# Cross attention with a routed second attention: the place of two score units and of the turned maxima

## The chip, the cores and the metric

The kernel runs on one core of a Trainium2 chip. The metric is the device time of one execution in microseconds (us), as the median of several runs. One further execution is profiled; times inside a step come from that one.

## What is computed

Two layers over `x` of 128 batches x 64 tokens x 128 features, with a context of the same shape. Layer 0 is cross attention with ReLU projections, layer 1 self attention whose four projections are each a full matrix plus two of eight experts of rank 16, picked per batch by a small gate:

```python
qp = relu(layernorm(x) @ Wq.T); kp = relu(ctx @ Wk.T); vp = relu(ctx @ Wv.T)
E = 8 ** -0.5 * einsum('bqhd,bkhd->bhqk', qh, kh)          # 16 heads of 8
x = x + einsum('bhqk,bkhd->bqhd', softmax(E), vh)
z = layernorm(x)                                            # layer 1
gates, idx = top2(softmax gate of mean over tokens of z)
p(z) = z @ Wm.T + sum_k gates[k] * (((z @ V[idx_k].T) * S[idx_k]) @ U[idx_k].T) + b   # for q, k, v, o
x = x + o(softmax(q k.T) v)
```

## The kernel before

The batches are cut into 16 chunks of 8 batches (4 pairs, 512 tokens). Each chunk passes both layers, so there are 32 chunk numbers n: 0 to 15 are layer 0, 16 to 31 layer 1. `STEPS` is a software pipeline of 32 steps written out by hand for every engine. In step g the attention of chunk `a` = g is finished, and for later chunks other stages run: `t` (`turned`) = g + 1, `m` and `v` = g + 2, `p` (`prep`) = g + 3, `ahead` = g + 4, `stat` = g + 5, and `d` (`done`) = g - 1. Each engine has one instruction stream and takes its instructions in the order in which the code writes them; a `wait_ge` holds up all that stands behind it on that engine.

Scores are computed twice. The first product, `scores(c, unit)` (eight units of eight matmuls, line 1083), gives scores in PSUM from which VectorE takes the row maxima, `maxima(c, unit)` (line 778). The two PSUM banks `s1` alternate, so unit u waits until the maximum of unit u - 2 is taken:

```python
if after(c.n * 8 + (unit - 1)):
    pe.wait_ge(max_ok, c.n * 8 + (unit - 1))
```

`max_parts(c)` (lines 786 to 793) splits the negated maxima into three bf16 parts, `maxT(c)` on TensorE turns them (line 1090) into the first columns of bank `s1[0]`, `maxT(c)` on ScalarE copies them to `mxT` (line 618), and `shift_in(c)` on SP's queue moves them by two DMAs into extra rows of the stacked queries (line 351). `scores(c, 0)` also waits for `mT_ok`, the copy of the chunk before, as it writes the same bank. The second product, `shifted(c, n)` (line 1103), then contracts over these rows too and gives scores less their maximum; `exps` (ScalarE, line 633), `times_values` (line 1117), the copy `products` (line 640), `turn` (line 1126) and `divide` (lines 799 and 808) follow. `shifted(a, 0)` needs the chunk's shift rows, `shifted(a, n)` the exponentials of unit n - 2, and `turn(a, 0)` the copied products.

Between these stand the projections of chunk `p`. Layer 0: `turn_ctx`, `turn_x`, `cross_keys` (line 987), `cross_queries` (line 991), with ScalarE's copies `ctx_turned` (line 554), `x_turned`, `first_part` (line 581), VectorE's `rest` (line 756), POOL's `low_part`, then `put_k`, `put_q`, `get_k`, `get_q` on SP's queue through DRAM. Layer 1: `query_ranks` (line 1012), `key_ranks` (line 1018), VectorE's `gate_rank` (line 771), `project` (lines 1022, 1023). VectorE has also the statistics of two layer norms (`ahead_stats`, `result_stats`) in layer 0, `pool_tokens` (line 740) and `values` in layer 1 (line 820). The gate runs twice, in steps 11 and 12 and in 18 and 19, and its scales hold up `turn(a, 0)` of steps 12 and 19.

Before the change, chunk n's units 0 to 5 stand in step n - 2 and units 6 and 7 in step n - 1; `max_parts` follows there, `maxT` stands behind `shifted(a, 5)`, right in front of `turn(a, 0)` and `scores(m, 0)`.

Of the kernel before, what the change touches and what calls it, by code (L numbers as in the profile page):

```python
# [47 lines left out]
def after(value):  # L48

    return value > 0  # L50


def xattn_ffn_kernel(nc, x, ctx_in, wq, wk, wv, gw1, gb1, gw2, gb2,
# [33 lines left out]
    with ExitStack() as st:  # L87
# [154 lines left out]
        def _(sp):  # L242
# [60 lines left out]
            def put_k(c):  # L303
                sp.wait_ge(k_lo, c.n + 1)
                if after(c.n - 1):
                    old = Chunk(c.n - 2)
                    sp.wait_ge(d_kget[old.r], old.w * 32 + 32)
                slots = kpd[c.k].rearrange("h d s t -> (h d) s t")
                sp.dma_start(slots[:, 0:3, :], kpart[c.k][:]).then_inc(d_kput[c.k], 16)
                sp.dma_start(slots[:, 3, :], kpart[c.k][:, 0, :]).then_inc(d_kput[c.k], 16)  # L310
                sp.dma_start(slots[:, 4:6, :], kpart[c.k][:, 0:2, :]).then_inc(d_kput[c.k], 16)
# [71 lines left out]
            for s in STEPS:  # L383
                if of(s.ahead, 0):
                    load_ctx(s.ahead)
                if of(s.ahead, 1):
                    load_cT(s.ahead)
                if of(s.far, 0):
                    load_x(s.far)
                if of(s.prep, 0):  # L390
                    put_k(s.prep)
                if of(s.prep, 1):
                    put_q(s.prep)
                if s.turned is not None:
                    shift_in(s.turned)
                if of(s.prep, 0):
                    put_q(s.prep)
                if of(s.prep, 1):
                    put_k(s.prep)
                if of(s.prep, 0):  # L400
                    get_k(s.prep)
                    get_q(s.prep)
                if of(s.prep, 1):
                    get_q(s.prep)
                    get_k(s.prep)
                if of(s.done, 0):
                    store_z(s.done)
                if of(s.done, 1):
                    store(s.done)
# [119 lines left out]
        def _(act):  # L529
# [133 lines left out]
            for s in STEPS:  # L663
                a, p, d, t, v = s.att, s.prep, s.done, s.turned, s.val
                exps(a, 0)
                if of(p, 0):
                    ctx_turned(p)
                exps(a, 1)
                if of(p, 0):
                    x_turned(p)  # L670
                if s.gate_end is not None:
                    gate_exp(s.gate_end)
                if of(s.ahead, 0):
                    ahead_apply(s.ahead, range(0, 2))
                if of(p, 0):
                    first_part(p, "k")
                exps(a, 2, 3)
                if s.gate is not None:
                    gate_hidden(s.gate)
                if s.g == 8:  # L680
                    act.wait_ge(d_vec, 11 * 16)
                    nc.scalar.mul(qbs_c[:], qb_c[:], SCALE).then_inc(w_done, 1)
                if p is not None:
                    first_part(p, "q")
                if of(p, 1):
                    first_part(p, "k")
                products(a, 0)
                exps(a, 4)
                if t is not None:
                    maxT(t)  # L690
                exps(a, 5)
                if of(s.ahead, 0):
                    ahead_apply(s.ahead, range(2, NP))
                if of(d, 1):
                    att_turned(d)
                if of(d, 0):
                    result_apply(d)
                exps(a, 6, 7)
                if of(d, 0):
                    z_turned(d)  # L700
                products(a, 1)
                if of(v, 0):
                    values(v)
# [3 lines left out]
        def _(dve):  # L707
# [182 lines left out]
            for s in STEPS:  # L890
                a, m, p, d, t, v = s.att, s.mxc, s.prep, s.done, s.turned, s.val
                if s.g == 0:
                    rest(p, "k")
                    rest(p, "q")
                    for u in range(6):
                        maxima(t, u)
                if of(p, 1):
                    gate_rank(p, "q", pa[1])
                if t is not None:
                    maxima(t, 6)  # L900
                    maxima(t, 7)
                if of(p, 1):
                    gate_rank(p, "k", pa[0])
                if t is not None:
                    max_parts(t)
                if s.gate_end is not None:
                    gate_weights(s.gate_end)
                if p is not None and s.g > 0:
                    rest(p, "kq"[p.layer])
                if of(d, 0):  # L910
                    result_stats(d)
                if p is not None and s.g > 0:
                    rest(p, "qk"[p.layer])
                if s.gate_end is not None:
                    gate_scales(s.gate_end)
                if of(s.stat, 0):
                    ahead_stats(s.stat)
                divide(a, 0)
                if m is not None:
                    maxima(m, 0)  # L920
                    maxima(m, 1)
                if of(v, 1):
                    gate_rank(v, "v", pa[0])
                if of(d, 1):
                    gate_rank(d, "o", pa[1])
                if m is not None:
                    maxima(m, 2)
                    maxima(m, 3)
                if s.gate is not None:
                    gate_logits(s.gate)  # L930
                if of(v, 1):
                    values(v)
                if of(d, 0):
                    pool_tokens(d)
                if m is not None:
                    maxima(m, 4)
                    maxima(m, 5)
                if of(d, 1):
                    result(d)
                divide(a, 1)  # L940
            gate_rank(LAST, "o", pa[1])
            result(LAST)

        @block.tensor
        def _(pe):
# [224 lines left out]
            for s in STEPS:  # L1170
# [7 lines left out]
                    turn_x(p)  # L1178
                if of(p, 1):
                    query_ranks(p)  # L1180
                if t is not None and s.g > 0:
                    scores(t, 6)
                    scores(t, 7)
                if of(p, 0):
                    cross_keys(p)
                if of(p, 1):
# [2 lines left out]
                shifted(a, 3)  # L1189
                times_values(a, 0)  # L1190
                times_values(a, 1)
                if s.gate is not None:
                    gate_hidden(s.gate, a)
                if of(p, 0):
# [10 lines left out]
                        scores(t, u)  # L1205
                shifted(a, 4)
                shifted(a, 5)
                if t is not None:
                    maxT(t)
                if s.gate is not None:  # L1210
                    pe.wait_ge(g_act, 1 + 2 * s.gate)
# [34 lines left out]
                if s.gate is not None:  # L1246
                    pe.wait_ge(g_dve, 1 + 15 * s.gate)
                turn(a, 1)
            turn_att(LAST, None)
            output_ranks(LAST)  # L1250
            output(LAST)
# [28 lines left out]
```

## Time and profile before

| | |
|---|---|
| median of 3 runs | 655.08 us |
| the runs | 654.9 to 660.47 us |
| the profiled execution | 651.91 us, span 650.2 us |
| granted TensorE clock, mean | 0.974 |
| TensorE busy | 93% of the span |
| VectorE, ScalarE, GpSimd busy | 72%, 50%, 32% |

The span is the profiled part of one execution, which with what lies around it took 651.91 us. PE is TensorE's matmuls, PEld its weight loads, DVE VectorE, ACT ScalarE, POOL GpSimd, SP the engine that issues most DMAs. The ends of matmuls are modelled and overlap the starts of the next, so starts say more than lengths.

### The profile page before, as it was taken

How to read it: one execution, taken by the hardware profiler on the slowest of the kernel's cores; microseconds unless marked ns; L12 is line 12 of the kernel's file. 1: busy time of each engine (PE TensorE's matmuls, PEld its weight loads, DVE VectorE, ACT ScalarE, POOL GpSimd, SP SyncE). 2: the span in 40 equal slices, each digit the busy share in tenths (PEclk: the TensorE clock that was granted, in tenths of full speed). 3: DMA queues.
4: the chain of work that ended last, by engine and by line, in shares of the span. 5: the costliest groups of instructions: out<-in, count | busy, mean ns of one | idle time of the engine just before them, and what ended most of it. 6: DMA issues, size and time to landing. Idle time of an engine off the chain costs nothing.

```text
span 650.2 us, 23583 instructions
## 1 busy us (share of the span) xinstructions
PE 602.8 (93%) x9754; PEld 435.3 (67%) x9754; DVE 471.2 (72%) x1253; ACT 327.6 (50%) x655; POOL 209.2 (32%) x323
## 2 busy tenths in 40 slices
PE   5628999999999999999999999999999999999995
PEld 2416777777777776666667667667766776676784
DVE  4835888888888887778777777576757666675753
ACT  4614788778888876645443332342333233323351
POOL 6422455554445533333212211220222022112010
PEclk9957999999999998999999999999999999999999
DMA  7994789989999887575687458546844774476111
GB/s 185 257 268 126 185 232 241 238 230 247 232 234 243 226 223 198 161 181 150 180 208 176 131 109 206 145 117 153 195 144 101 183 173 136 106 190 157 39 38 33
DMA packets 131511, 113.43 MB, mean 174 GB/s; under 512 B 17805, under 2 KB 113997, under 8 KB 128333
## 3 DMA queue, kind: packets, MB, share of 16 engines
q1 hardware_dynamic: 131206, 111.88, 67.6%
q8 instruction: 77, 1.26, 0.9%
q14 instruction: 30, 0.24, 0.1%
q10 hardware_dynamic: 198, 0.05, 0.1%
HBM read 64.05 MB, written 46.14 MB: 169 GB/s over the span
## 4 chain that ended last, share of the span: by engine, by line
PE 80%; DVE 5%; issue 5%; ACT 4%; DMA 3%; SPq 1%; POOL 1%; ACTq 0%; DVEq 0%
PE ps_s L1083 19%; PE ps_av L1117 10%; PE ps_s L1103 8%; PE ps_a L1022 5%; PE ps_a L1023 4%; PE ps_av L1126 3%; PE ps_a L1051 3%; PE ps_a L1066 3%; PE ps_a L1018 3%; PE ps_a L1012 2%; PE ps_a L1045 2%; PE ps_a L1030 2%; PE ps_a L1052 2%; PE ps_a L1067 2%; PE ps_a L987 2%
## 5 line engine op out<-in xcount | busy, mean ns | idle before, releaser
L633 ACT ACTIVATE prob<-ps_s 128x512 f32<-128x512 f32 x256 | 144.2, 598 | 113.7 <-PE ps_s L1103 112.4
L778 DVE TENSOR_REDUCE mx<-ps_s 128x8 f32<-128x512 f32 x256 | 164.9, 687 | 10.6 <-PE ps_s L1083 7.2
L1083 PE MATMUL ps_s<-kbd,qst 96*64 96x128 bf16 x2048 | 143.6, 294 | 12.1 <-ACT mxT L618 7.7
L1083 PEld LDWEIGHTS ps_s<-kbd,qst 96*64 96x64 bf16 x2048 | 104.3, 124 | 54.9 <-issue 37.3
L1103 PEld LDWEIGHTS ps_s<-qst,kbd 102*128 102x128 bf16 x2048 | 85.9, 117 | 44.1 <-issue 39.1
L1103 PE MATMUL ps_s<-qst,kbd 102*128 102x64 bf16 x2048 | 91.9, 199 | 11.2 <-DMA qst<-mxT 10.7
L453 POOL CAST qpart<-q_rest 128x512 bf16<-128x512 f32 x32 | 19.5, 610 | 226.7 <-DVE q_rest L756 226.7
L1117 PEld LDWEIGHTS ps_av<-prob,vbd 128*18 128x18 f32 x4096 | 60.3, 98 | 35.4 <-issue 21.1
L1117 PE MATMUL ps_av<-prob,vbd 128*18 128x64 f32 x4096 | 82.1, 221 | 0.5 <-issue 0.3
L808 DVE TENSOR_TENSOR att<-ps_av,rden 64x128 f32<-64x128 f32 x256 | 73.9, 289 | 4.8
L640 ACT COPY av_sb<-ps_av 128x512 f32<-128x512 f32 x64 | 37.5, 586 | 64.4 <-PE ps_av L1117 64.0
L490 POOL TENSOR_TENSOR x<-x,att 128x256 f32<-128x256 f32 x32 | 23.4, 730 | 89.9 <-DVE att L808 89.9
L820 DVE TENSOR_TENSOR vbd<-ps_a,vb_bc 64x512 f32<-64x512 f32 x32 | 22.1, 689 | 38.5 <-PE ps_av L1117 38.3
L1126 PE MATMUL ps_av<-ident,av_sb 128*128 128x128 f32 x256 | 41.8, 287 | 2.9 <-DVE sg_o L869 2.9
L455 POOL TENSOR_TENSOR qpart<-q_rest,qpart 128x512 bf16<-128x512 f32 x32 | 37.3, 1164 | 2.6
L455 POOL TENSOR_TENSOR kpart<-k_rest,kpart 128x512 bf16<-128x512 f32 x32 | 37.2, 1161 | 2.6
L756 DVE SCALAR_TENSOR_TENSOR q_rest<-ps_a,qbs_c,qpart 128x256 f32<-128x256 f32 x32 | 14.0, 479 | 29.8 <-ACT qpart L581 29.8
L453 POOL CAST kpart<-k_rest 128x512 bf16<-128x512 f32 x32 | 19.5, 611 | 48.3 <-DVE k_rest L756 48.3
L1022 PE MATMUL ps_a<-cT,wT 128*128 128x512 f32 x64 | 34.3, 618 | 0.0
L498 POOL TENSOR_TENSOR z<-x,ob_bc 128x512 f32<-128x512 f32 x16 | 20.4, 1273 | 43.0 <-DVE ctx_sb L832 43.0
L1126 PEld LDWEIGHTS ps_av<-ident,av_sb 128*128 128x128 f32 x256 | 28.2, 143 | 8.8 <-issue 3.5
L1023 PE MATMUL ps_a<-xn,wT 128*128 128x512 f32 x64 | 32.7, 592 | 0.0
(125 smaller groups left out, 910.6 us busy)
## 6 DMA issues: line engine op xcount, KB each, us to landing
kbd<-k_parts_dram SPq DMA_DIRECT2D x64, 384.0 KB, 6.8
qst<-q_parts_dram SPq DMA_DIRECT2D x96, 256.0 KB, 5.5
k_parts_dram<-kpart SPq DMA_DIRECT2D x32, 384.0 KB, 2.6
q_parts_dram<-qpart SPq DMA_DIRECT2D x32, 384.0 KB, 3.2
k_parts_dram<-kpart SPq DMA_DIRECT2D x32, 256.0 KB, 2.8
x<-in_x_dram SPq DMA_DIRECT2D x16, 256.0 KB, 6.4
ctx_sb<-in_ctx_dram SPq DMA_DIRECT2D x16, 256.0 KB, 6.4
k_parts_dram<-kpart SPq DMA_DIRECT2D x32, 128.0 KB, 2.7
```

The source lines that it names most:

```text
L453: nc.gpsimd.tensor_copy(part[c.k][:, order[0], :], rest[:]).then_inc(mid, 1)
L455: nc.gpsimd.tensor_tensor(part[c.k][:, order[1], :], rest[:], part[c.k][:, order[0], :], ALU.subtract).then_inc(lo, 1)
L633: nc.scalar.activation(prob[n % 4].rearrange("p h t -> p (h t)"), s2[n % 2][:], ACT.Exp).then_inc(exp_ok, 1)
L640: nc.scalar.copy(av_sb[couple][:], av[0][:]).then_inc(av_ok, 1)
L778: nc.vector.tensor_reduce(mx[:].rearrange("q b (g j p) -> q g j b p", g=4, p=2)[:, g, :, :, couple], s1[unit % 2][:].rearrange("q (j b k) ...
L808: last = nc.vector.tensor_tensor(att[c.k][S * b:S * b + S, 2 * couple:2 * couple + 2, :].rearrange("q p (s e c d) -> q (p s) e c d", s=2, ...
L1022: nc.tensor.matmul(bank[:], W(p + "W"), cT[c.r][:], start=True, stop=False)
L1023: nc.tensor.matmul(bank[:], W(p + "U"), xvs[p][:], start=False, stop=True).then_inc(done, 1)
L1083: last = nc.tensor.matmul(s1[unit % 2][S * a:S * a + S, 128 * j:128 * j + 128], qst[c.r][0:ROWS, h, p, :], kbd[c.r][0:ROWS, h, :, p], star ...
L1103: last = nc.tensor.matmul(s2[n % 2][:, S * j:S * j + S], kbd[c.r][:, h, :, p], qst[c.r][:, h, p, :], start=True, stop=True)
L1117: last = nc.tensor.matmul(av[0][32 * (h % 4):32 * (h % 4) + 2 * VW, 256 * (p % 2) + S * g:256 * (p % 2) + S * g + S], vbd[c.k][:, p, h, :] ...
L1126: last = nc.tensor.transpose(av[1][:, 128 * s:128 * s + 128], av_sb[couple][:, 128 * s:128 * s + 128], ident[:])
```

## The change

Units 6 and 7 of a chunk move from the middle of step n - 1 to the end of step n - 2, behind `turn(a, 1)` on TensorE and behind `divide(a, 1)` on VectorE. In every step but 0, `max_parts` is VectorE's first work, TensorE's `maxT` stands behind `times_values(a, 1)`, that is behind the second product `shifted(a, 3)` and ahead of the query projections, and ScalarE's copy behind `exps(a, 2, 3)`. On SP's queue `shift_in` goes ahead of layer 1's `put_q`; in layer 0 its place does not change.

```diff
--- before.py
+++ after.py
@@ -389,10 +389,10 @@
                     load_x(s.far)
                 if of(s.prep, 0):
                     put_k(s.prep)
+                if s.turned is not None:
+                    shift_in(s.turned)
                 if of(s.prep, 1):
                     put_q(s.prep)
-                if s.turned is not None:
-                    shift_in(s.turned)
                 if of(s.prep, 0):
                     put_q(s.prep)
                 if of(s.prep, 1):
@@ -675,6 +675,8 @@
                 if of(p, 0):
                     first_part(p, "k")
                 exps(a, 2, 3)
+                if t is not None and s.g > 0:
+                    maxT(t)
                 if s.gate is not None:
                     gate_hidden(s.gate)
                 if s.g == 8:
@@ -686,7 +688,7 @@
                     first_part(p, "k")
                 products(a, 0)
                 exps(a, 4)
-                if t is not None:
+                if s.g == 0:
                     maxT(t)
                 exps(a, 5)
                 if of(s.ahead, 0):
@@ -892,17 +894,13 @@
                 if s.g == 0:
                     rest(p, "k")
                     rest(p, "q")
-                    for u in range(6):
+                    for u in range(8):
                         maxima(t, u)
+                if t is not None:
+                    max_parts(t)
                 if of(p, 1):
                     gate_rank(p, "q", pa[1])
-                if t is not None:
-                    maxima(t, 6)
-                    maxima(t, 7)
-                if of(p, 1):
                     gate_rank(p, "k", pa[0])
-                if t is not None:
-                    max_parts(t)
                 if s.gate_end is not None:
                     gate_weights(s.gate_end)
                 if p is not None and s.g > 0:
@@ -938,6 +936,9 @@
                 if of(d, 1):
                     result(d)
                 divide(a, 1)
+                if m is not None:
+                    maxima(m, 6)
+                    maxima(m, 7)
             gate_rank(LAST, "o", pa[1])
             result(LAST)
 
@@ -1178,9 +1179,6 @@
                     turn_x(p)
                 if of(p, 1):
                     query_ranks(p)
-                if t is not None and s.g > 0:
-                    scores(t, 6)
-                    scores(t, 7)
                 if of(p, 0):
                     cross_keys(p)
                 if of(p, 1):
@@ -1189,6 +1187,8 @@
                 shifted(a, 3)
                 times_values(a, 0)
                 times_values(a, 1)
+                if t is not None and s.g > 0:
+                    maxT(t)
                 if s.gate is not None:
                     gate_hidden(s.gate, a)
                 if of(p, 0):
@@ -1205,7 +1205,7 @@
                         scores(t, u)
                 shifted(a, 4)
                 shifted(a, 5)
-                if t is not None:
+                if s.g == 0:
                     maxT(t)
                 if s.gate is not None:
                     pe.wait_ge(g_act, 1 + 2 * s.gate)
@@ -1246,6 +1246,9 @@
                 if s.gate is not None:
                     pe.wait_ge(g_dve, 1 + 15 * s.gate)
                 turn(a, 1)
+                if m is not None:
+                    scores(m, 6)
+                    scores(m, 7)
             turn_att(LAST, None)
             output_ranks(LAST)
             output(LAST)
```

## Rows read from the trace of the kernel before

**Rows 1.** The page, its first part: busy us, share of the span, instructions of TensorE.

```profile
PE 602.8 (93%) x9754; PEld 435.3 (67%) x9754; DVE 471.2 (72%) x1253; ACT 327.6 (50%) x655; POOL 209.2 (32%) x323
```

**Rows 2.** What TensorE waited for: us in total, times, longest us.

```profile
PE ps_s L1083 <- ACT mxT L618: 7.7, 26, 0.3
...
PE ps_av L1126 <- DVE sg_o L869: 2.9, 2, 1.6
```

**Rows 3.** Busy us by stretch: length, PE, PEld, DVE, ACT, POOL, PEclk, DMA share, GB/s.

```profile
87.31:102.46 15.15, 14.85 (x292) 11.24 (x291) 13.15 (x44) 12.53 (x27) 8.05 (x14) 1.00 0.88 233
249.00:252.00 3.00, 3.00 (x37) 2.48 (x37) 1.74 (x6) 1.90 (x5) 2.51 (x6) 0.51 0.69 250
513.09:535.30 22.21, 21.91 (x321) 15.40 (x318) 15.19 (x34) 7.55 (x14) 4.73 (x5) 1.00 0.64 158
```

**Rows 4.** Timeline of TensorE, a step of layer 0: start, us, engine, line, operation.

```profile
86.82 0.65 PE L1126 MATMUL ps_av<-ident,av_sb 128*128 128x128 f32 x4
87.31 0.69 PE L1103 MATMUL ps_s<-qst,kbd 102*128 102x64 bf16 x16
...
88.84 1.10 PE L1083 MATMUL ps_s<-kbd,qst 96*64 96x128 bf16 x16
89.88 1.12 PE L987 MATMUL ps_a<-cT,wT 128*128 128x512 f32 x2
...
94.42 0.66 PE L1126 MATMUL ps_av<-ident,av_sb 128*128 128x128 f32 x4
95.38 1.10 PE L1083 MATMUL ps_s<-kbd,qst 96*64 96x128 bf16 x16 [0.30 <-ACT mxT L618]
...
98.04 1.23 PE L1083 MATMUL ps_s<-kbd,qst 96*64 96x128 bf16 x16
```

**Rows 5.** Timeline of ScalarE in the same step.

```profile
88.51 0.59 ACT L554 COPY cT<-ps_a 128x512 f32<-128x512 f32 x1
...
91.04 0.60 ACT L581 ACTIVATE kpart<-ps_a 128x512 bf16<-128x512 f32 x1 [0.20 <-PE ps_a L987]
...
93.78 0.59 ACT L640 COPY av_sb<-ps_av 128x512 f32<-128x512 f32 x1
```

**Rows 6.** Timeline of VectorE in the same step.

```profile
89.52 1.29 DVE L778 TENSOR_REDUCE mx<-ps_s 128x8 f32<-128x512 f32 x2 [0.21 <-PE ps_s L1083]
...
91.71 0.75 DVE L756 SCALAR_TENSOR_TENSOR k_rest<-ps_a,kpart 128x256 f32<-128x256 f32 x2
...
93.80 0.76 DVE L756 SCALAR_TENSOR_TENSOR q_rest<-ps_a,qpart 128x256 f32<-128x256 f32 x2
...
97.29 1.29 DVE L778 TENSOR_REDUCE mx<-ps_s 128x8 f32<-128x512 f32 x2
```

**Rows 7.** Timeline of TensorE, a step of layer 1.

```profile
490.44 0.60 PE L1126 MATMUL ps_av<-ident,av_sb 128*128 128x128 f32 x4
...
495.69 1.13 PE L1022 MATMUL ps_a<-cT,wT 128*128 128x512 f32 x2
```

**Rows 8.** Timeline of VectorE in the same step.

```profile
492.85 0.69 DVE L771 TENSOR_TENSOR xn<-ps_a,sg_q 128x512 f32<-128x512 f32 x1
```

**Rows 9.** Timeline of VectorE at the seam of the layers.

```profile
295.46 1.29 DVE L778 TENSOR_REDUCE mx<-ps_s 128x8 f32<-128x512 f32 x2
...
298.28 0.69 DVE L771 TENSOR_TENSOR xn<-ps_a,sg_q 128x512 f32<-128x512 f32 x1
```

**Rows 10.** Timeline of TensorE at the same place.

```profile
294.14 0.66 PE L1126 MATMUL ps_av<-ident,av_sb 128*128 128x128 f32 x4
...
299.53 1.12 PE L1022 MATMUL ps_a<-cT,wT 128*128 128x512 f32 x2
```

**Rows 11.** Timeline of TensorE, step 30.

```profile
618.75 0.69 PE L1103 MATMUL ps_s<-qst,kbd 102*128 102x64 bf16 x16
...
623.21 0.61 PE L1126 MATMUL ps_av<-ident,av_sb 128*128 128x128 f32 x4
```

**Rows 12.** DMA issues: tiles, queue, count, KB each, median us to landing.

```profile
qst<-q_parts_dram SPq DMA_DIRECT2D x96, 256.0 KB, 5.5
```

## Prediction of the time after the change

> **What bounds the kernel now.** I read the page first: TensorE is 93% busy [rows 1]. That looks like a kernel bound by TensorE alone, so the second view is what TensorE waits for. It waits 26 times, at most 0.3 us, for ScalarE's copy of the turned maxima, 7.7 us in all [rows 2]. That is the wait the change is about: `maxT` stands right in front of `turn(a, 0)` and `scores(m, 0)`, and the score unit may not write its PSUM bank before `mxT` has been copied out.
>
> An idle column understates such a wait, since the tail of one matmul hides the front of it. So I read starts, not ends, in the timeline of TensorE. Call T the start of `turn(a, 1)`, which closes a step, and S the start of `shifted(a, 0)`, which opens the next. In the step of layer 0 shown, T = 86.82 and S = 87.31: four transposes take 0.49 us start to start when nothing waits. The same four transposes in front of `scores(m, 0)` take 95.38 - 94.42 = 0.96 us [rows 4]. The wait costs 0.47 us a step, not 0.30. The Trainium skill (Perfetto Trace Analysis, Identifying the Most-Contended Engine) says that matmul busy time is a poor measure because the matmuls are pipelined; the starts agree. By the idle column the whole wait is worth 7.7 us, by the starts 27 x 0.47 = 12.7 us.
>
> The third view is each engine by stretch: in this step VectorE is busy 13.15 of 15.15 us and the DMA engines 0.88; in a step of layer 1 it is 15.19 of 22.21 [rows 3]. So in layer 0 VectorE has 2 us free per step. Its timeline shows where: from the maxima of units 6 and 7 at 89.52 to the maxima of the next step's chunk at 97.29 it runs with hardly a gap [rows 6]. In layer 0 TensorE and VectorE are balanced; in layer 1 TensorE alone binds.
>
> **What the change does.** Per chunk nothing is added or taken away: same matmuls, maxima, copies, DMAs. Three things move. (a) `scores(m, 6)` and `(m, 7)` (8 matmuls each, 1.03 us the pair) go from between `shifted(a, 1)` and `shifted(a, 2)` to behind `turn(a, 1)`, one step earlier, with their two maxima behind `divide(a, 1)`. (b) `max_parts`, `maxT` and the copy go ahead of the step's projections. (c) In layer 1 `shift_in` goes ahead of `put_q`.
>
> (c) costs nothing: the projections feed `put_q`, and `maxT` now stands ahead of them, so the two small DMAs find their data sooner than `put_q` does, and `get_q`, `get_k` behind them wait for `put_q` anyway. In layer 0 `shift_in` keeps its place behind `put_k`, and has half a step to land.
>
> (b) frees the 0.47 us. It gives back little at its old place: `turn(a, 0)` waits there for the copy of the products. That copy starts at 93.78 and takes 0.59, ending at 94.37, and the transposes start at 94.42 [rows 4, 5]; so `maxT` lay in a wait. At its new place its two bf16 transposes cost TensorE about 0.11 us a step, my estimate; four fp32 transposes take 0.49, so the bounds are 0 and 0.25.
>
> (a) is the costly part, and I work it out by stage.
>
> **Layer 0 with all its side work, steps 1 to 10.** The new S is T + 0.49 + 1.04 for the pair (88.84 to 89.88 [rows 4]) + 0.05 because unit 7 must wait for the maximum of unit 5: S = T + 1.58 where it was T + 0.49. ScalarE's row of work after S is `exps 0`, the copy of the turned context, `exps 1`, the copy of x, two normalisations, `first_part(k)`. It hangs on S, not on T. `first_part(k)` started at 91.04 = S + 3.73 after 0.20 us of waiting for `cross_keys` [rows 5]. Cross_keys now comes sooner after S, so that wait goes, and ScalarE itself sets S + 3.45. It ends 0.60 later at S + 4.05 = T + 5.63. `rest(k)` on VectorE started at 91.71 = T + 4.89 [rows 6], so it is 0.74 late. From there VectorE is a chain: `rest(k)` to `rest(q)` 2.09 us, of which some 0.2 was waiting; `rest(q)`, two statistics, `divide(a, 0)` to the maximum of unit 0, 97.29 - 93.80 = 3.49; and `scores(m, 2)` starts 98.04 - 97.29 = 0.75 after that maximum starts, since it takes over its bank. New: T + 5.63 + 1.89 + 3.49 + 0.75 = T + 11.76. Before: 98.04 - 86.82 = T + 11.22. Everything behind (3.93 us to the next T) is TensorE's own. So a step costs +0.54 us.
>
> TensorE's own path is shorter than that. Behind the transposes of x it now finds `cross_keys`, whose context copy ends at 88.51 + 0.59 = S + 1.79 while TensorE is there at 88.84 - 87.31 = S + 1.53: a stall of 0.31 that the pair of score units used to cover. From `cross_keys` to `turn(a, 0)` it took 94.42 - 89.88 = 4.54. With `maxT` it now reaches `turn(a, 0)` at S + 1.84 + 4.54 + 0.11 = S + 6.49 = T + 8.07 against 94.42 - 86.82 = T + 7.60, +0.47, and then saves 0.47. TensorE breaks even, and VectorE decides: 10 x 0.54 = **+5.4 us**. Bounds: 0 if VectorE's chain has slack that I don't see, +0.8 a step if `first_part(k)` also comes late. Step 11 lacks the second statistics and step 12 waits for the gate: **-0.2** together.
>
> **Steps 13 to 30, projections of layer 1.** The step shown starts at T = 490.44 and its first projection at 495.69 = T + 5.25 [rows 7]. TensorE would reach it at T + 5.23 in the new order (the pair moved, two long matmuls now next to each other without the switch, some 0.15 saved, `maxT` 0.11 added). But the projection needs `gate_rank(q)`, which now stands behind both maxima and `max_parts`. It started right behind the divisions at 492.85 = T + 2.41 and takes 0.69 [rows 8]; the two maxima and `max_parts` in front of it take 91.71 - 89.52 = 2.19 [rows 6], so it ends at T + 5.29. So +0.07, then -0.49 at `scores(m, 0)`: -0.42 a step, ten steps: **-4.2**; steps 13 and 14, with statistics in front: **-0.6**; step 19, which waits for the gate's scales and not for `mxT`: 0.
>
> **Steps 14 to 16, the seam.** Here VectorE writes layer 1's values and still sums layer 0's tokens before the maxima of units 4 and 5. These start at 295.46 [rows 9], 1.32 us after T = 294.14 [rows 10]. The moved `scores(m, 6)` wants to start at T + 0.49 and may only at 295.46 + 0.64 + 0.05 = T + 2.01, unit 7 at T + 2.65. `gate_rank(q)`, which started at 298.28 = T + 4.14 [rows 9], goes 2.19 back and ends at T + 7.02, and the projection, at 299.53 = T + 5.39 before [rows 10], starts at T + 7.07: +1.68 - 0.49 = +1.2, three times: **+3.6**. What is queued behind the waiting score unit is all of TensorE. Bounds +0.8 and +1.7 each.
>
> **Steps 29 and 30.** No projections fill the step. From 618.75 to 623.21, 4.46 us, TensorE had the pair of units as cover for the exponentials [rows 11]. Without it `shifted(a, 2)` waits for the first exponential, and `maxT` finds `max_parts` only about 3.2 us after S, which puts `turn(a, 0)` at S + 4.67. The pair's 1.03 is paid elsewhere, so +1.24 for each, less 0.42 where scores follow: **+2.0**.
>
> **Sum.** 5.4 - 0.2 - 4.2 - 0.6 + 3.6 + 2.0 = +6.0 us, on the profiled execution's span of 650.2 us (its time 651.91), 0.9%. I add 0.6 for DMA: `get_q` takes 5.5 us to land [rows 12], POOL hands over its parts 0.6 to 0.7 us later in a step, and in about one step in three it landed just before `scores(m, 0)` asked; VectorE's lateness hides most of this. The profiled execution lies 0.5% below the median of the runs, 655.08; on that median 6.6 us give 661.7.
>
> **Rivals.**
> 1. TensorE decides alone (the reading of [rows 1]). Then layer 0 has only its path, and if the context copy is not late either, each step saves 0.3 to 0.45: 27 x 0.38 = -10, and 645. For it: 93%. Against: the chain of [rows 6], and the seam's score unit, whose wait is a plain condition in the code. It decides if `rest(k)` starts within 4.9 us of T in layer 0. A weaker form, with layer 0 even, the seam and the end as I say: 0.0 + 3.6 + 2.0 - 5.0 = +0.6, about 655. The Trainium skill (same page and section) says to take the engine of highest occupancy as the most contended, which here would point at this rival.
> 2. More stalls than I count: the query parts land late. With VectorE and POOL 0.6 later each step and DMA engines 0.88 busy, `scores(m, 0)` waits 0.5 us more in ten steps, +5: 667. Against: VectorE's chain hides up to 0.5 of it.
> 3. The clock. TensorE waits twice for the gate's scales, at most 1.6 us [rows 2], and after the first of these, from 249 to 252 us, the granted clock was 0.51 [rows 3], the level of 1.2 GHz. The seam's three waits are 1.5 us each. If each is followed by such 3 us, 3 x 1.5 us more: 666. Against: they are a little shorter.
>
> **How the numbers follow.** Forecast 0.52 (its own range 658 to 665), weak form of rival 1 0.20, its strong form 0.06, rivals 2 and 3 together 0.22. The range from 654 to 668 leaves out the strong form and the ends of the rest. About 1% is what a measurement of this kernel can tell from no change, 6.55 us, and the forecast lies on that border. Faster by over 1%: 0.05. Within 1%: the weak form, and half of the forecast, 0.45. Slower: the other half and rivals 2 and 3, 0.50.
>
> **What would show it.** In the profile after: no wait for `mxT` in front of `scores(m, 0)`, transposes there 0.5 us start to start; layer 0's period 15.7 instead of 15.15, with `scores(m, 2)` waiting for the maximum of unit 0; layer 1's period 21.8 instead of 22.2; three waits of 1.5 us for maxima behind `turn(a, 1)` near 294, 314 and 334 us; last two steps 1 us longer. I am wrong if the period of layer 0 stays at 15.15 or falls.

## The result: 1.3% slower, and where the time is

| | before | after |
|---|---|---|
| median | 656.08 us (4 runs) | 665.07 us (4 runs) |
| range | 654.9 to 660.47 | 661.73 to 666.24 |
| profiled execution | 651.91, span 650.2 | 665.42, span 663.7 |
| TensorE busy | 602.8 us, 93% | 610.2 us, 92% |

The ratio is 1.0129, with a 95% interval from 1.0092 to 1.0166. I had said 661.7 us in a range from 654 to 668.

The two profiled executions lie 13.5 us apart, the medians 9.0; the single executions after the change spread over 4.5 us. I read the places from the profiles and the size of the whole from the medians.

First what TensorE waited for after the change:

```profile
PE ps_s L1084 <- DVE mx L780: 8.6, 16, 1.4
...
PE ps_a L988 <- ACT cT L554: 2.9, 12, 0.2
```

The 26 waits for the copied maxima [rows 2] are gone, as the change does what it says. In their place stand waits for VectorE's maxima (8.6 us in 16 waits, where the profile before had 2.5 us in 7) and 12 waits for the copied context, where it had none.

**A step of layer 0.** TensorE's timeline of the step that answers to [rows 4]; T is now 87.03, S 88.66:

```profile
87.03 0.66 PE L1127 MATMUL ps_av<-ident,av_sb 128*128 128x128 f32 x4
87.62 1.11 PE L1084 MATMUL ps_s<-kbd,qst 96*64 96x128 bf16 x16
88.66 0.72 PE L1104 MATMUL ps_s<-qst,kbd 102*128 102x64 bf16 x16
...
90.52 1.12 PE L988 MATMUL ps_a<-cT,wT 128*128 128x512 f32 x2 [0.24 <-ACT cT L554]
...
95.18 0.66 PE L1127 MATMUL ps_av<-ident,av_sb 128*128 128x128 f32 x4
95.77 1.10 PE L1084 MATMUL ps_s<-kbd,qst 96*64 96x128 bf16 x16
...
98.85 1.23 PE L1084 MATMUL ps_s<-kbd,qst 96*64 96x128 bf16 x16 [0.36 <-DVE mx L780]
```

`scores(m, 0)` follows its transposes after 0.59 us where it took 0.96. But `scores(m, 2)` starts at T + 11.82, not T + 11.22, and the row names VectorE's maximum as what it waited for. VectorE in the same step, beside [rows 6]:

```profile
92.73 0.76 DVE L758 SCALAR_TENSOR_TENSOR k_rest<-ps_a,kpart 128x256 f32<-128x256 f32 x2 [0.91 <-ACT kpart L581]
...
94.65 0.72 DVE L758 SCALAR_TENSOR_TENSOR q_rest<-ps_a,qpart 128x256 f32<-128x256 f32 x2
...
98.10 2.72 DVE L780 TENSOR_REDUCE mx<-ps_s 128x8 f32<-128x512 f32 x4
```

VectorE sat idle 0.91 us in front of `rest(k)`, waiting for ScalarE, and was then late for the rest of the chain. I read this idle time as the price of the pair of score units that now stands ahead of S: S is at T + 1.63, where it was at T + 0.49, and ScalarE's next exponential needs what TensorE does from S on.

**The seam.** TensorE at the end of step 14, beside [rows 10], and the granted clock around it (columns as in [rows 3]):

```profile
298.81 0.66 PE L1127 MATMUL ps_av<-ident,av_sb 128*128 128x128 f32 x4
300.87 1.23 PE L1084 MATMUL ps_s<-kbd,qst 96*64 96x128 bf16 x16 [1.41 <-DVE mx L780]
302.04 0.72 PE L1104 MATMUL ps_s<-qst,kbd 102*128 102x64 bf16 x16
302.60 1.91 PE L1013 MATMUL ps_a<-cT,wT 128*128 128x512 f32 x2
304.30 1.91 PE L1019 MATMUL ps_a<-cT,wT 128*128 128x512 f32 x2
...
307.42 1.08 PE L1023 MATMUL ps_a<-cT,wT 128*128 128x512 f32 x2
```

```profile
298.80:302.00 3.20, 1.79 (x22) 1.13 (x20) 3.10 (x6) 0.00 (x0) 0.00 (x0) 1.00 0.64 178
302.00:306.50 4.50, 4.50 (x35) 2.20 (x34) 3.86 (x11) 1.08 (x2) 0.73 (x1) 0.62 1.05 227
321.00:326.00 5.00, 3.59 (x43) 2.55 (x38) 4.82 (x12) 0.93 (x2) 0.65 (x1) 0.72 0.91 217
343.00:351.00 8.00, 6.59 (x80) 3.84 (x83) 7.25 (x17) 1.68 (x4) 0.00 (x0) 0.79 0.98 196
```

The moved unit waits 1.41 us for VectorE. Right behind that, `query_ranks` and `key_ranks` take 1.70 us each, start to start, where 0.86 to 0.96 is usual: the clock is at the level of 1.2 GHz for most of 302 to 306.5 (0.62 in the mean). The same follows the two other waits.

By stage, from the starts of the transposes that close each step (all differences of starts from the two timelines):

| steps | period before | period after | difference | my term |
|---|---|---|---|---|
| 1 to 10 | 15.15, one 15.48 | 15.74, two of 16.05 and 16.14 | +6.3 | +5.4 |
| 11, 12 | 16.08, 17.45 | 16.24, 16.43 | -0.9 | -0.2 |
| 13, 14 | 17.66, 19.42 | 17.46, 19.27 | -0.4 | -0.6 |
| 15 to 17 | 19.56, 19.56, 22.33 | 22.36, 21.69, 25.07 | +7.7 | +3.6 |
| 18, 19 | 22.71, 23.29 | 22.64, 23.38 | 0.0 | -0.4 |
| 20 to 28 | 22.21 | 21.92 | -2.6 | -3.8 |
| 29, 30 | 16.80, 10.58 | 17.96, 13.19 | +3.8 | +2.0 |

The waits at the ends of steps 14 to 16 show in the periods 15 to 17. The work ahead of step 1 gives the remaining -0.4.

### The profile page after: what moved, and what is told of

The parts are those of the page before. It is cut to its first block, busy times and chain, and to the rows that moved or that the text cites. A ratio compares the mean times of both kernels' runs of the same rounds, so it can differ in the third digit from the quotient of the medians.

```text
span 663.7 us, 23583 instructions
## 1 busy us (share of the span) xinstructions
PE 610.2 (92%) x9754; PEld 434.8 (66%) x9754; DVE 472.5 (71%) x1253; ACT 329.0 (50%) x655; POOL 209.2 (32%) x323
## 4 chain that ended last, share of the span: by engine, by line
PE 72%; DVE 12%; ACT 5%; DMA 3%; issue 3%; DVEq 1%; SPq 1%; POOL 1%; ACTq 0%; POOLq 0%
PE ps_s L1084 17%; PE ps_av L1118 9%; PE ps_s L1104 7%; PE ps_a L1023 5%; PE ps_av L1127 4%; PE ps_a L1024 4%; PE ps_a L1052 3%; PE ps_a L1067 3%; DVE mx L780 3%; PE ps_a L1013 3%; PE ps_a L1046 2%; PE ps_a L1019 2%; PE ps_a L1053 2%; PE ps_a L1031 2%; PE ps_a L1068 2%
## 5 line engine op out<-in xcount | busy, mean ns | idle before, releaser
L633 ACT ACTIVATE prob<-ps_s 128x512 f32<-128x512 f32 x256 | 140.4, 597 | 137.0 <-PE ps_s L1104 136.8
L1084 PEld LDWEIGHTS ps_s<-kbd,qst 96*64 96x64 bf16 x2048 | 101.8, 123 | 46.0 <-issue 19.4
L1104 PEld LDWEIGHTS ps_s<-qst,kbd 102*128 102x128 bf16 x2048 | 84.2, 118 | 54.8 <-issue 46.2
L1104 PE MATMUL ps_s<-qst,kbd 102*128 102x64 bf16 x2048 | 93.5, 200 | 14.0 <-DMA qst<-mxT 11.6
L801 DVE RECIPROCAL rden<-ps_av 128x32 f32<-128x32 f32 x64 | 22.3, 348 | 14.8 <-PE ps_av L1127 14.6
```

The costliest lines, as they stand in the source:

```text
L633: nc.scalar.activation(prob[n % 4].rearrange("p h t -> p (h t)"), s2[n % 2][:], ACT.Exp).then_inc(exp_ok, 1)
L1084: last = nc.tensor.matmul(s1[unit % 2][S * a:S * a + S, 128 * j:128 * j + 128], qst[c.r][0:ROWS, h, p, :], kbd[c.r][0:ROWS, h, :, p], star ...
L1104: last = nc.tensor.matmul(s2[n % 2][:, S * j:S * j + S], kbd[c.r][:, h, :, p], qst[c.r][:, h, p, :], start=True, stop=True)
```

## The experiments

**1. The score units alone.** `maxT` on TensorE and its copy on ScalarE return to their old places. ScalarE's lines are shown; TensorE's are the same, behind `times_values(a, 1)` and behind `shifted(a, 5)`.

```diff
                 exps(a, 2, 3)
-                if t is not None and s.g > 0:
-                    maxT(t)
...
                 exps(a, 4)
-                if s.g == 0:
+                if t is not None:
                     maxT(t)
```

> The changed kernel, but TensorE's maxT and ScalarE's copy stay at their old places (behind shifted 5 and behind exps 4). Only the score units 6 and 7, their maxima and max_parts are moved. Theory: the moved units are the whole loss, and the moved maxT only gives back. So this is slower than the changed kernel: scores(m, 0) waits 0.95 us start to start behind the transposes again, layer 0's period stays near 15.74 us because VectorE sets it, layer 1's rises from 21.92 to 22.1 to 22.3. About 668 us, ratio 1.015 to 1.022. Rival: the earlier maxT and its copy are what costs (they stand ahead of the projections); then the time returns to that of the kernel before, 656 us, and layer 0's period to 15.15.

Measured: 669.9 us, ratio 1.0239 (1.0181 to 1.0298). Layer 0's period is 15.73, layer 1's 22.29. The view of this kernel's waits of TensorE has the wait for the copy again:

```profile
PE ps_s L1082 <- ACT mxT L618: 7.9, 27, 0.3
PE ps_s L1082 <- DVE mx L778: 6.2, 10, 1.4
```

So the moved units are the loss, and the moved `maxT` gives back 0.37 us a step in layer 1 (22.29 to 21.92) and nothing in layer 0, where VectorE sets the period. At the end it costs: steps 29 and 30 take 17.45 and 11.19 here, 17.96 and 13.19 in the changed kernel. The ratio is a little above what I expected, and the steps don't explain that: steps 1 to 30 are 1.8 us longer than in the changed kernel's profile, the span 5.8 us, the rest of it ahead of step 1 and behind the last step.

**2. `maxT` alone.** The kernel before, with `maxT` at the changed kernel's place and the units at their old one. TensorE's lines; ScalarE's copy moves likewise.

```diff
                 times_values(a, 1)
+                if t is not None and s.g > 0:
+                    maxT(t)
...
                 shifted(a, 5)
-                if t is not None:
+                if s.g == 0:
                     maxT(t)
```

> The kernel before, with only TensorE's maxT moved behind times_values 1 and ScalarE's copy behind exps 3; units 6 and 7 stay in the middle of the step. Theory: in layer 0 max_parts ends at T + 5.0, just ahead of maxT's new place at T + 5.2, and VectorE's chain sets the period, which stays at 15.15 to 15.25; in layer 1 max_parts ends 0.6 us after maxT is reached, so that a new wait eats the 0.36 us saved at scores(m, 0): period 22.2 to 22.5. About 655 to 660 us, ratio 0.998 to 1.006. Rival, TensorE alone decides: 0.36 us less in each of 28 steps, 646 us.

Measured: 671.66 us, ratio 1.0269 (1.0198 to 1.0341), a clear miss. Layer 0 is as expected (15.25) and layer 1 near it (22.55), but I had not followed the seam and the last steps. The view of this kernel's waits of TensorE, then `maxT` at the end of step 14 in its timeline, and the granted clock behind it in the view by stretch:

```profile
PE ps_s L1092 <- DVE mxp L795: 18.3, 20, 2.1
```

```profile
302.58 0.31 PE L1092 MATMUL ps_s<-identb,mxp 128*96 128x128 bf16 x2 [2.06 <-DVE mxp L795]
```

```profile
302.00:308.00 6.00, 5.42 (x10) 2.13 (x10) 2.30 (x12) 1.05 (x2) 0.90 (x2) 0.72 0.07 23
```

`maxT` stands where VectorE has not finished `max_parts`: 20 waits, 18.3 us, the longest at the seam (2.06 us, three times, with the granted clock at 0.72 behind the first and the third and 1.00 behind the second; periods 15 to 17: 23.13, 21.43, 25.91). Steps 29 and 30 take 17.94 and 13.33, with a wait of 1.4 us for `max_parts` in each. The two halves of the change need one another: only with the units moved ahead is `max_parts` ready when `maxT` asks in layer 1.

**3. The wait taken away by itself.** The kernel before; TensorE turns the maxima ahead of `shifted(a, 4)`, where it would wait for the copied products anyway, and ScalarE copies them ahead of `exps(a, 4)`.

```diff
-                exps(a, 4)
                 if t is not None:
                     maxT(t)
+                exps(a, 4)
...
+                if t is not None and s.g > 0:
+                    maxT(t)
                 shifted(a, 4)
                 shifted(a, 5)
-                if t is not None:
+                if s.g == 0:
                     maxT(t)
```

> The kernel before, with maxT placed ahead of shifted 4 on TensorE, where turn(a, 0) waits for the copied products anyway, and ScalarE's copy ahead of exps 4. Nothing else moves, units 6 and 7 neither. The wait for the copy in front of scores(m, 0) goes. Theory of two bounds: layer 1, bound by TensorE, 0.36 us less per step (22.21 to 21.85), layer 0, bound by VectorE's chain, no change (15.15); some 6 us less, 650 us, ratio 0.988 to 0.993. Rival, TensorE alone decides in both layers: 0.36 less in each of 29 steps, 645 us, and layer 0's period 14.8.

Measured: 648.77 us, ratio 0.9917 (0.9881 to 0.9953). Layer 1's period is 21.84 (from 22.21), layer 0's stays at 15.15, though `scores(m, 0)` starts 0.37 us sooner there too. The timeline of this kernel's TensorE in layer 0 shows where that goes:

```profile
95.97 0.66 PE L1126 MATMUL ps_av<-ident,av_sb 128*128 128x128 f32 x4
96.56 1.10 PE L1083 MATMUL ps_s<-kbd,qst 96*64 96x128 bf16 x16
...
99.60 1.23 PE L1083 MATMUL ps_s<-kbd,qst 96*64 96x128 bf16 x16 [0.32 <-DVE mx L778]
```

`scores(m, 0)` starts 0.59 after the transposes, and `scores(m, 2)` then waits 0.32 us for VectorE's maximum. In layer 0 the kernel before was bound by both engines at once. This kernel has the gain that the change was after, without moving the score units. Part of it goes again in steps 29 and 30 (16.98 and 11.13, from 16.80 and 10.58). The medians carry the gain, not the two profiles: the profiled executions took 652.01 us here and 651.91 before the change, and that one lies 4.2 us below the median of its kernel. The same kernel, measured a second time:

> The kernel before with maxT ahead of shifted 4 and the copy ahead of exps 4, once more in more rounds, beside the form with POOL's other order. If layer 1's 0.36 us a step is the whole gain, the ratio is 0.989 to 0.993 again, and layer 0's period 15.15.

Measured: 650.93 us, ratio 0.991 (0.9875 to 0.9944); layer 0's period 15.15 in most steps, layer 1's 21.84.

**4. VectorE's chain.** The changed kernel, with the second statistics out of the chain.

```diff
-                if of(s.stat, 0):
-                    ahead_stats(s.stat)
                 divide(a, 0)
...
                     maxima(m, 3)
+                if of(s.stat, 0):
+                    ahead_stats(s.stat)
```

> The changed kernel, with VectorE's second statistics (ahead_stats, 1.15 us a step in layer 0) moved from ahead of divide(a, 0) to behind the maxima of units 2 and 3. Same work, other order. Theory: VectorE's chain from rest(k) to the maximum of unit 0 makes scores(m, 2) wait in layer 0; taken out of the chain, the period falls from 15.74 to TensorE's own 15.3, ten steps, 4 us less: 660 us, ratio 1.005 to 1.009. Rival: TensorE's stall for the context copy and its own work make the 15.74; then nothing changes, ratio 1.013.

Measured: 663.63 us, ratio 1.0144 (1.008 to 1.0208): the ratio is not the one I expected, and the time can't tell this kernel from the changed one. The profile can. Layer 0's period is 15.49 in eight of ten steps (one 15.61, one 16.10), from 15.74. The timeline of its TensorE:

```profile
99.14 1.14 PE L1065 MATMUL ps_a<-wT,cT 128*128 128x128 f32 x8
100.21 1.11 PE L1084 MATMUL ps_s<-kbd,qst 96*64 96x128 bf16 x16
...
104.01 0.66 PE L1127 MATMUL ps_av<-ident,av_sb 128*128 128x128 f32 x4
104.76 1.23 PE L1084 MATMUL ps_s<-kbd,qst 96*64 96x128 bf16 x16
```

`scores(m, 2)` now waits for nothing, 1.07 us behind the values. Of the 0.42 us won there, 0.16 goes again at `scores(m, 6)`, which starts 0.75 instead of 0.59 behind its transposes, because the statistics now stand in front of the maximum that it needs. So VectorE's chain was what held layer 0 at 15.74. What holds it at 15.49 is the subject of experiment 9.

**5. The seam undone.** The changed kernel with chunks 16, 17 and 18 at the old places. The other places (`maxT` on both engines, the maxima and `max_parts` on VectorE) are guarded in the same way.

```diff
+        OLD = (16, 17, 18)
...
-                if m is not None:
+                if m is not None and m.n not in OLD:
                     scores(m, 6)
                     scores(m, 7)
...
                     query_ranks(p)
+                if t is not None and t.n in OLD:
+                    scores(t, 6)
+                    scores(t, 7)
```

> The changed kernel, with units 6 and 7, max_parts and maxT of the three chunks 16, 17 and 18 alone back at their old places, so that steps 14 to 16 don't end with the moved units. Theory: behind turn(a, 1) of steps 14, 15 and 16 they wait 1.4 us for VectorE, which writes layer 1's values and sums layer 0's tokens first, and the granted clock falls after each of the three waits. Undone there, the periods of steps 15, 16 and 17 (22.36, 21.69, 25.07) return to those of the kernel before (19.56, 19.56, 22.33) and the granted clock stays at 1.00: 7 to 8 us less than the changed kernel, ratio 1.000 to 1.003. Rival: only the wait itself is lost and the clock falls for another reason; then 3.5 us less, ratio 1.007.

Measured: 658.58 us, ratio 1.0031 (1.0004 to 1.0057). Periods 15 to 17 are 19.55, 19.56, 22.33, those of before, and the clock holds. By stretch, this kernel's 300 to 320 us:

```profile
300.00:320.00 20.00, 19.70 (x315) 13.59 (x313) 15.92 (x42) 9.08 (x18) 6.51 (x10) 1.00 0.58 166
320.00:340.00 20.00, 19.70 (x311) 13.55 (x308) 15.92 (x41) 9.45 (x19) 5.83 (x9) 1.00 0.74 190
340.00:360.00 20.00, 19.70 (x289) 12.94 (x288) 14.74 (x33) 7.20 (x14) 4.73 (x5) 1.00 0.70 175
```

From 1.0129 to 1.0031 is 6.4 us by the ratios and 7.7 in the profile. How much of it is the wait and how much the clock, experiment 4 tells, which has the same three waits. In its profiled execution the clock fell behind the first (0.70 from 302 to 307 us) and held behind the other two. TensorE's waits there, and the stretches around them:

```profile
322.37 1.23 PE L1084 MATMUL ps_s<-kbd,qst 96*64 96x128 bf16 x16 [1.40 <-DVE mx L780]
...
343.24 1.24 PE L1084 MATMUL ps_s<-kbd,qst 96*64 96x128 bf16 x16 [1.41 <-DVE mx L780]
```

```profile
320.00:325.00 5.00, 3.60 (x46) 2.25 (x41) 4.82 (x11) 0.97 (x3) 0.51 (x1) 1.00 0.90 225
342.00:350.00 8.00, 6.76 (x90) 4.12 (x91) 6.50 (x16) 2.54 (x5) 0.00 (x0) 1.00 0.93 191
```

Its periods 15 to 17 are 22.35, 20.86 and 23.63 (experiment 6: 22.24, 20.86, 23.66). With the clock held, a step with the wait costs 20.86 - 19.56 = 1.30 us and 23.63 - 22.33 = 1.30 us, some 3.9 us for the three. The other 3.8 of the changed kernel's 7.7 us went with the clock, and that part differs from one profiled execution to another.

The third move, `shift_in` ahead of `put_q`, had no experiment of its own. It stayed in experiment 5, where the periods 15 to 17 are those of before to 0.01 us, so it costs nothing there.

**6. The end undone.** The kernel of experiment 5 with other chunks at the old places.

```diff
-        OLD = (16, 17, 18)
+        OLD = (30, 31)
```

> The changed kernel, with units 6 and 7, max_parts and maxT of chunks 30 and 31 alone at their old places. Theory: in the last two steps with turned maxima no projection covers the exponentials and max_parts, and the moved units were that cover. Periods of steps 29 and 30 (17.96, 13.19) return to 16.8 and 10.58: 3.8 us less than the changed kernel, ratio 1.006 to 1.009. Rival: the loss there is the clock's, at random; then one of the two periods stays long, under 2 us less.

Measured: 660.87 us, ratio 1.0086 (1.0051 to 1.0121); periods 29 and 30 are 16.82 and 10.57, as before the change. This undoes all the moved pieces at once. Experiments 1 and 2 tell them apart: with the units alone moved the two steps take 17.45 and 11.19, with `maxT` alone 17.94 and 13.33. So the pair's missing cover is some 0.6 us in each step, and the early `maxT`, which waits for `max_parts`, costs about as much again: 17.96 - 17.45 = 0.5 us in step 29, and in step 30, with the clock held as in experiment 5, 12.07 - 11.19 = 0.9 us.

**7. Both sides of the balance.** The kernel of experiment 3 with the statistics of experiment 4.

```diff
-                if of(s.stat, 0):
-                    ahead_stats(s.stat)
                 divide(a, 0)
...
                     maxima(m, 3)
+                if of(s.stat, 0):
+                    ahead_stats(s.stat)
```

> The kernel before, with maxT ahead of shifted 4 and its copy ahead of exps 4 (as in the run that gave 0.9917), and with ahead_stats behind the maxima of units 2 and 3. Units 6 and 7 keep their old place. Theory of two bounds: in layer 0 the saved 0.36 us came to nothing because VectorE's chain set the 15.15; with the statistics out of the chain the period falls to 14.8 to 14.9, ten steps, 3 us less than that run: ratio 0.984 to 0.989. Rival: layer 0 is held by something else (ScalarE, DMA); then the period stays at 15.15 and the ratio at 0.992.

Measured: 649.6 us, ratio 0.989 (0.9835 to 0.9945). The two bounds are as said: five undisturbed steps of layer 0 fall to 14.62 to 14.73, lower than expected. But the mean of the ten is 15.16, which is what the rival said, since a third limit appears in the view of its TensorE's waits:

```profile
PE ps_s L1083 <- DMA qst<-q_parts_dram: 4.3, 4, 1.5
```

In some steps the query parts land too late (period 16.95 at worst). By time it can't be told from experiment 3.

**8. The repairs together.** The changed kernel with the seam and the end undone, and the statistics late as in experiment 4.

```diff
+        OLD = (16, 17, 18, 30, 31)
```

> The changed kernel with the three repairs together: chunks 16, 17, 18, 30 and 31 at the old places, ahead_stats behind the maxima of units 2 and 3. Theory: what is left of the change is, in layer 0, TensorE's own stall for the context copy and maxT's issue, 0.34 us in ten steps, and in layer 1 a gain of 0.29 in nine: some 13 to 14 us less than the changed kernel and near the kernel before, ratio 0.994 to 1.002. If the parts don't add up, the ratio stays above 1.003.

Measured: 655.67 us, ratio 0.9974 (0.9944 to 1.0003). The parts add up: periods 15 to 17 are 19.56, 19.56 and 22.35, and 29 and 30 are 16.80 and 10.58, as before the change. Layer 0 takes 15.48 to 15.54 in six of ten steps and 15.86 to 16.45 in the other four, where the kernel before has 15.15; layer 1 has 21.93 for 22.21. What the two make together can't be told from nothing.

**9. Cover for the context copy.** The kernel of 8, the two turns ahead of `shifted(a, 0)` in layer 0; ScalarE copies the context ahead of its first exponential and x ahead of its second.

```diff
+                if of(p, 0):
+                    turn_ctx(p)
+                    turn_x(p)
                 shifted(a, 0)
                 shifted(a, 1)
-                if of(p, 0):
-                    turn_ctx(p)
-                    turn_x(p)
```

> The repaired form of the changed kernel (chunks 16, 17, 18, 30, 31 at the old places, ahead_stats behind the maxima of units 2 and 3), and in layer 0 the turns of context and x ahead of shifted 0, with ScalarE's copies ahead of exps 0 and 1. Theory: of the 0.34 us by which layer 0's period (15.49) still exceeds 15.15, 0.31 is TensorE waiting in front of cross_keys for the copied context, which the moved units used to cover; with shifted 0 and 1 as cover it goes, cross_keys waits for nothing, and the period is 15.1 to 15.2: 3 to 4 us less than the repaired form, ratio 0.989 to 0.994. Rival: the period is VectorE's or ScalarE's after all and stays at 15.4 to 15.5, ratio 0.997.

Measured: 654.49 us, ratio 0.9987 (0.996 to 1.0015): my theory falls, the rival holds. The period stays at 15.43 to 15.59 in eight of ten steps, with two of 16.09 and 16.22. The wait for the context is gone and another stands where there was none. The timeline of this kernel's TensorE:

```profile
90.64 0.42 PE L1111 MATMUL ps_s<-qst,kbd 102*128 102x64 bf16 x8
91.26 0.45 PE L1111 MATMUL ps_s<-qst,kbd 102*128 102x64 bf16 x8 [0.20 <-ACT prob L634]
```

`shifted(a, 3)` now waits for the exponential that ScalarE does later for it. So the limit is not the one copy. I take it to be ScalarE's row of work behind S, where whichever item TensorE needs first, the other is late; no run shortened that row, so this is not shown.

**10. POOL's order.** The kernel of 7, with `result_rstd` behind the low part of q on POOL, so that the query parts leave sooner.

```diff
-                if of(s.done, 0):
-                    result_rstd(s.done)
                 if s.prep is not None:
                     low_part(s.prep, "qk"[s.prep.layer])
+                if of(s.done, 0):
+                    result_rstd(s.done)
```

> The run with both the early copy and the later statistics on the kernel before (0.989), with POOL's result_rstd (four small operations, 1.8 us) moved behind the low part of q. There layer 0's undisturbed period was 14.64, but four of ten steps waited up to 1.2 us and more for the query parts to land. Theory: the query parts leave POOL 1.8 us sooner, so put_q and get_q are sooner and those waits go; all ten steps near 14.64 to 14.9, 4 to 5 us less, ratio 0.980 to 0.985. Rival: the late rstd makes turn_z wait for ScalarE's normalised z, a new wait in each step, and the ratio stays at 0.99 or rises.

Measured: 655.26 us, ratio 0.9978 (0.9954 to 1.0003). The waits for the query parts are gone, and the rival's wait is there. Of the view of this kernel's waits of TensorE, from 72 to 232 us:

```profile
PE ps_a L999 <- ACT z L600: 5.6, 8, 0.7
```

`turn_z` waits up to 0.7 us for the normalised z, and layer 0's period is 15.55 to 15.57 in nine of ten steps, one 15.99.

## Why the prediction held, and which of its terms were off

**The direction and the main mechanism held.** Layer 0: I had `scores(m, 2)` at T + 11.76 and it came at T + 11.82; the context stall at 0.31, and `turn_x` to `cross_keys` took 0.84 instead of 0.53; `first_part(k)` at S + 3.45 against 92.10 - 88.66 = 3.44 (the rows that I gave make it 3.73 - 0.20 = 3.53); `rest(k)` at T + 5.63 against 92.73 - 87.03 = 5.70. The period was 15.74, not 15.69; that and two longer steps, whose cause is open, make +6.3 of my +5.4. Experiments 3 and 4 show from both sides that VectorE's chain sets it: more speed for TensorE doesn't shorten the step, a shorter chain does. Rival 1 is thereby out, in its weak form too.

**Steps 11 and 12** were -0.9 for my -0.2. In step 12 TensorE waits 1.18 us for the gate's scales, where it waited 1.61, and behind it the clock holds, where it was 0.51 before the change [rows 3]. I had no term for that. The changed kernel by stretch:

```profile
255.00:258.00 3.00, 2.96 (x43) 2.59 (x44) 2.16 (x7) 2.31 (x6) 2.76 (x6) 1.00 0.67 237
```

**Layer 1's gain was too large.** The term was 0.49 us saved at `scores(m, 0)`. The profile gives 0.95 to 0.59, that is 0.36, in the change and in experiment 3 alike. My 0.49 was the time of the transposes in front of `shifted(a, 0)`; in front of a score unit they take 0.59 with no wait at all. The other part of the term was right: the projection started at 506.98 - 501.64 = T + 5.34 for my T + 5.32. So 0.29 a step, not 0.42, and in step 18 only 0.07. TensorE in the changed kernel:

```profile
501.64 0.60 PE L1127 MATMUL ps_av<-ident,av_sb 128*128 128x128 f32 x4
...
506.98 1.12 PE L1023 MATMUL ps_a<-cT,wT 128*128 128x512 f32 x2
```

**The seam was half counted.** The wait was placed and sized as it came (unit 6 at T + 2.06 for my T + 2.01). But the projection started at 307.42 - 298.81 = T + 8.61, not T + 7.07: the missing 1.54 us is the half clock, which I had as rival 3, apart from the forecast, with a chance that was too small. +3.6 became +7.7. Experiment 5 shows the lower clock go with the wait. In experiment 4, behind the two waits with the clock held, the projection started at T + 7.04 and T + 7.05: the term for the wait was right, and what the sum left out is the clock.

**The end was half counted.** I had +2.0 and it was +3.8. Step 29 is +1.2 for my 0.8, step 30 +2.6 for my 1.2. In step 30 `maxT` started at 633.95 - 630.77 = S + 3.18, as I had it, but everything around it ran slowly, the granted clock from 632 to 640 being 0.79. The changed kernel by stretch:

```profile
632.00:640.00 8.00, 7.29 (x160) 5.77 (x164) 3.67 (x12) 4.98 (x10) 0.00 (x0) 0.79 0.05 11
```

The clock in that place varies from one execution to another: in the kernel of experiment 5, which has the same last steps, it was 1.00 and step 30 took 12.07, not 13.19. So 1.5 us of step 30 is what the waits cost, and 1.1 us the clock.

**DMA.** I had added 0.6 us for query parts that land late. In the changed kernel such waits are 1.4 us in all, 1.0 of them in one wait, against 1.9 before; that VectorE's lateness hides them, as I had argued, fits but was not tried. They come out most where both other bounds are lifted (4.3 us in experiment 7).

**The sum.** 6.0 us by my terms, 13.5 between the profiled executions, 8.5 by the ratio. The forecast of 661.7 was low by 3 us, the measured time just past the forecast's own range of 658 to 665, and of my two halves the slower one came true. The terms missed together by 7.5 us, more than the forecast itself and mostly to one side, and more than half of that is the clock at the seam and at the end: that was rival 3, and its 666 is nearer to the measured 665.07 than my 661.7. That the time still lies well inside the range is in part luck. The profiled execution before the change was 4.2 us faster than the median of its kernel, so the medians moved by 9.0 us where the steps that I had worked on moved by 13.5.

## What to carry to other kernels

In a pipeline written out by hand, a block of TensorE's work that stands between two stages is cover for what the other engines do there. Before moving it, look at what hangs on the instruction behind which it stood and how much slack the other engines have in that stage, not in the mean. A wait is cheapest taken away where it is: here the same 0.36 us a step of layer 1 was to be had by turning the maxima a few instructions earlier, in a gap that existed already, and that kernel is 0.9% faster where the large move was 1.3% slower. Where two engines were balanced, in layer 0, a gain of 0.37 us on TensorE was worth nothing, and a delay of VectorE's chain was paid in full.

## What the runs showed of the hardware that I had not expected

At the seam of the changed kernel, waits of TensorE of 1.41 us were each followed by several microseconds at a lower granted clock (0.62, 0.72 and 0.79 in the stretches shown), while experiment 5, without those waits, had 1.00 there. The first of them cost 1.54 us on top of its own length. The Trainium skill (Perfetto Trace Analysis, Matmul Optimizations) says that the matmul engine scales its power with its utilization, so that matmuls should run back to back in batches. The seam agrees, but the same wait at the same place does not always cost the clock: in experiment 4, which differs only in the place of the statistics, two of the three waits left it at 1.00. It goes the other way as well. In layer 1 the changed kernel waits as long once more, and keeps its clock. Its TensorE, and the stretches there:

```profile
402.34 0.66 PE L1127 MATMUL ps_av<-ident,av_sb 128*128 128x128 f32 x4 [1.39 <-DVE sg_o L871]
```

```profile
401.00:403.00 2.00, 0.66 (x6) 0.50 (x8) 1.28 (x5) 0.94 (x2) 1.92 (x3) 1.00 0.30 85
403.00:406.00 3.00, 3.00 (x39) 2.23 (x40) 2.83 (x8) 0.81 (x2) 1.48 (x2) 1.00 0.92 317
```

Experiment 4 has the same wait of 1.39 us in the same step, and its clock fell behind it; the step took 24.84 us where the changed kernel's took 23.38. Its TensorE, and the stretch:

```profile
399.21 0.66 PE L1127 MATMUL ps_av<-ident,av_sb 128*128 128x128 f32 x4 [1.39 <-DVE sg_o L871]
```

```profile
399.00:403.00 4.00, 3.79 (x26) 2.64 (x27) 2.96 (x8) 0.59 (x1) 2.36 (x2) 0.70 0.86 290
```

Of the three waits of 2.06 us in experiment 2, too, one left the clock at 1.00. So neither the length of such a wait nor its place in the program decides alone; what does is not shown. The price of a wait at the seam was measured here, varies between executions, and can't be carried over as a rule.

In layer 0, four fp32 transposes are followed after 0.49 us by the second product's matmuls (102 rows, 128 columns of weights), but only after 0.59 by the first product's (96 rows, 64 columns), both without a wait in the profile. Why was not tried.
